# Moving the node sum and the router product to a bank of the V products, and splitting the next x earlier

## What was changed

- The sum and the router product leave the two task banks for `o_bank[0]`, one of the two banks of the products with V. The other tasks are numbered anew, so they take turns on the task banks without these two. The sum now waits until VectorE has scaled pair 2 out of that bank, and the V products of pair 4 (unit 10) wait until the router's chain on VectorE has read it.
- K group 3 goes ahead of the third O tile.
- The split of the next x starts in unit 5, step 2 (`XT_AT`), one quarter a step, and VectorE's part comes behind the step's logits and copy rather than ahead of them.
- The second half of unit 6 gets 2 chunks rather than 0, and unit 7 gets 2 a half rather than 3.

```diff
--- before.py
+++ after.py
@@ -31,6 +31,7 @@
 ACT_ROOT = (6, 2)
 DVE_ROOT = (6, 3)
 EXP_LEAD = 10
+XT_AT = {(5, 2): 0, (5, 3): 1, (6, 0): 2, (6, 1): 3}
 
 TOTAL_UNITS = 2
 DVE_COPIES = [4 * u + 3 for u in range(16) if u not in (5, 6, 7, 8)]
@@ -39,7 +40,7 @@
 
 TASKS = [
     ("V", 0), ("V", 1), ("V", 2), ("V", 3),
-    ("K", 2), ("O-", 0), ("O-", 1), ("Q", 3), ("O-", 2), ("K", 3),
+    ("K", 2), ("O-", 0), ("O-", 1), ("Q", 3), ("K", 3), ("O-", 2),
     ("O-", 3),
     ("Q+", 0), ("K+", 0), ("sum-", 0), ("S-", 0), ("route-", 0), ("S-", 1),
     ("Q+", 1), ("S-", 2), ("K+", 1), ("S-", 3),
@@ -47,7 +48,7 @@
 ]
 
 COST = {"sum-": 0.7, "route-": 0.1}
-HALF_SLOTS = [4, 4] * 2 + [3, 3] * 4 + [4, 0] + [3, 3] + [2, 1.5] + [3.3, 3.3] * 7
+HALF_SLOTS = [4, 4] * 2 + [3, 3] * 4 + [4, 2] + [2, 2] + [2, 1.5] + [3.3, 3.3] * 7
 
 AHEAD = [("Q+", 0), ("K+", 0), ("Q+", 1), ("K+", 1), ("Q+", 2)]
 
@@ -213,10 +214,9 @@
 
 
         EMPTIED = {0: -1, 5: 0, 7: 1, 8: 2, 9: 3, 11: 4, 13: 5, 15: 6}
-        bank_of = {}
-        for k, t in enumerate(TASKS):
-            bank_of[t] = k % 2
-        assert len(TASKS) % 2 == 0
+        in_p_bank = [t for t in TASKS if t[0] not in ("sum-", "route-")]
+        bank_of = {t: k % 2 for k, t in enumerate(in_p_bank)}
+        assert len(in_p_bank) % 2 == 0
 
         def done_by(b, task):
 
@@ -233,7 +233,7 @@
                 "M": (act_mixed, DT, i + 1 - DT),
             }[k]
 
-        order = TASKS
+        order = in_p_bank
 
         def bank_user_before(task, kind, kind_before):
 
@@ -254,6 +254,8 @@
                 return o_bank[AHEAD.index(task) - 2]
             if b == B and task[0] in ("O-", "S-"):
                 return (s_bank + t_bank)[task[1]]
+            if task[0] in ("sum-", "route-"):
+                return o_bank[0]
             return p_bank[bank_of[task]]
 
         def wo_home(b):
@@ -303,7 +305,9 @@
                 wait(eng, dve_pt, b, len(DVE_COPIES), 0)
             elif c == 0 and b == B and name == "S-":
                 wait(eng, dve_y, b, NT, 0)
-            elif c == 0:
+            elif c == 0 and name == "sum-":
+                wait(eng, dve_scaled, b, PAIRS, 3 if kind[2] else 0)
+            elif c == 0 and name != "route-":
                 wait_bank(eng, b, task, kind, kind_before)
             if name[0] in "QK":
                 which = "QK".index(name[0])
@@ -393,9 +397,11 @@
                                    att[:, u % 4, j, m * P:(m + 1) * P], ident[:, :])
             mm.then_inc(pe["turn"], 1)
 
-        def pe_pv(eng, b, pair):
+        def pe_pv(eng, b, pair, routed):
 
             g, bank = (pair % PAIRS) // 2, o_bank[pair % 2]
+            if routed:
+                wait(eng, dve_route, b, 4, 1 - 4)
             wait(eng, dve_scaled, b, PAIRS, pair - 1)
             wait(eng, dve_weight, b, PAIRS, pair + 1)
             for half in range(2):
@@ -444,7 +450,7 @@
                 for task, c in work[j]:
                     pe_chunk(eng, b, task, c, kind, kind_before)
                 if closes:
-                    pe_pv(eng, b, u // 2 - 1)
+                    pe_pv(eng, b, u // 2 - 1, u == 10 and has_prev)
 
 
         def act_task(eng, b, task, kind):
@@ -532,12 +538,13 @@
                         wait(eng, pe["K"], b, GROUPS, GROUPS)
                         wait(eng, ld_at, b, 16, 16)
                     eng.activation(xt[:, 0, j, :], stage[:, j, :], ACT.Copy).then_inc(act_at, 1)
-                if u == 6 and has_next:
-                    if j == 0:
+                if (u, j) in XT_AT and has_next:
+                    t = XT_AT[u, j]
+                    if t == 0:
                         wait(eng, pe["K"], b, GROUPS, GROUPS)
                         wait(eng, pe["Q"], b, GROUPS, GROUPS)
                         wait(eng, ld_xt, b, 16, 32)
-                    eng.activation(xt[:, 0, j, :], stage[:, j, :], ACT.Copy).then_inc(act_xt, 1)
+                    eng.activation(xt[:, 0, t, :], stage[:, t, :], ACT.Copy).then_inc(act_xt, 1)
                 r = HG * u + j
                 e = r + EXP_LEAD
                 exps = e >= 0 and ((attends and e < STEPS) or (has_next and e >= STEPS))
@@ -718,15 +725,16 @@
             has_prev, has_next, attends = kind
             work = plan(u, kind) if u >= 0 else [[]] * HG
             for j in range(HG):
-                if u == 6 and has_next:
-                    wait(eng, act_xt, b, DT, DT + j + 1)
-                    dve_low(eng, xt[:, 1, j, :], stage[:, j, :], xt[:, 0, j, :]).then_inc(dve_xt, 1)
                 r = HG * u + j
                 ahead = u + TOTAL_UNITS
                 if (attends and r + LEAD < STEPS) or (has_next and r + LEAD >= STEPS):
                     dve_logits(eng, b, r + LEAD)
                 if attends and r >= 0 and r in DVE_COPIES:
                     dve_turned(eng, b, r)
+                if (u, j) in XT_AT and has_next:
+                    t = XT_AT[u, j]
+                    wait(eng, act_xt, b, DT, DT + t + 1)
+                    dve_low(eng, xt[:, 1, t, :], stage[:, t, :], xt[:, 0, t, :]).then_inc(dve_xt, 1)
                 if j == 1 and ahead >= 0 and (attends if ahead < UNITS else has_next):
                     dve_total(eng, b, ahead)
                 if j == 3 and u >= 0 and u % 2 == 0 and attends:
```

## The program it belongs to

```python
x = _layernorm(x + _L0_gnn_ref(x, adj, adj, Wq, Wk, Wv, Wo), axis=-1)
x = _layernorm(x + _L1_gnn_ref(x, adj, router_w, router_b, expert_w, bn_gamma, bn_beta), axis=-1)

# layer 0, per head (hd = 32)
a = q @ k.T * scale + (adj + adj)        # (512, 512)
p = softmax(a)                           # rows that are all zero give 0
o = p @ v                                # then o @ Wo.T

# layer 1
scores = x.mean(axis=1) @ router_w + router_b
W = expert_w[argmax(scores)]
out = adj @ (x @ W)
# batch norm over all nodes of the graphs with the same expert, then relu
```

## Where the time went without the edit

| what | value |
|---|---|
| time, median of 3 runs | 2375.71 us (2373.45 to 2376.99) |
| span of the profiled execution | 2373.7 us |
| TensorE (PE) busy | 2191.6 us, 92% |
| VectorE (DVE) busy | 1677.4 us, 71% |
| ScalarE (ACT) busy | 1638.1 us, 69% |
| GpSimd (POOL) busy | 1747.5 us, 74% |
| chain that ended last | PE 69%, POOL 10%, DVE 9%, issue 4% |

### Its profile

How to read it: one execution, slowest core, us unless ns; L and a number is a source line. 1 busy time by engine, 2 the same in 40 slices (tenths; PEclk the granted TensorE clock), 3 DMA queues, 4 the chain that set the end, 5 groups by cost and what they waited for, 6 DMA issues and landing times.

```text
span 2373.7 us, 48551 instructions
## 1 busy us (share of the span) xinstructions
PE 2191.6 (92%) x14496; PEld 1704.6 (72%) x14496; DVE 1677.4 (71%) x4296; ACT 1638.1 (69%) x3876; POOL 1747.5 (74%) x3196
## 2 busy tenths in 40 slices
PE   5789999999999999999999999999999999998864
PEld 3557677777777777777777777777777777776653
DVE  4676868677676867767685867767686776867568
ACT  3676777676676767677676767767676766767357
POOL 3778878787777878777787878777787877777224
PEclk8889999999999999999999999999999999999987
DMA  5897574756657484665657475665747566564877
GB/s 178 270 289 222 156 228 135 252 150 185 192 159 222 140 259 133 201 189 178 194 151 244 139 234 157 193 195 154 227 141 254 140 186 197 175 198 143 319 279 288
DMA packets 212900, 471.60 MB, mean 199 GB/s; under 512 B 40800, under 2 KB 48992, under 8 KB 205856
## 3 DMA queue, kind: packets, MB, share of 16 engines
q1 hardware_dynamic: 211872, 467.45, 63.9%
q10 hardware_dynamic: 768, 1.05, 0.2%
HBM read 269.11 MB, written 65.01 MB: 141 GB/s over the span
## 4 chain that ended last, share of the span: by engine, by line
PE 69%; POOL 10%; DVE 9%; issue 4%; SPq 3%; DMA 2%; ACT 2%; ACTq 0%; POOLq 0%; DVEq 0%
PE t_bank L392 14%; PE p_bank L292 12%; PE p_bank L293 12%; PE p_bank L294 12%; PE o_bank L411 9%; PE s_bank L370 7%; POOL fold L785 5%; POOL fold L787 3%; POOL fold L792 2%; SPq L816 2%; DVE xt L645 1%; DMA qk_w<-qk_split 1%; DVE att L591 1%; PE o_bank L402 1%; DVE sup L645 0%
## 5 line engine op out<-in xcount | busy, mean ns | idle before, releaser
L785 POOL TENSOR_TENSOR fold<-att 128x256 f32<-128x256 f32 x1024 | 766.2, 748 | 348.0 <-DVE nmax L591 248.8
L591 DVE CUSTOM_DVE_ANT_0 att<-s_bank,adj_t 128x512 f32<-128x512 f32 x1024 | 693.7, 683 | 362.2 <-PE s_bank L370 361.6
L485 ACT ACTIVATE att<-att,nmax 128x512 f32<-128x512 f32 x1024 | 738.5, 722 | 165.3 <-POOL fold L785 158.8
L551 ACT ACTIVATE pt<-t_bank 128x512 f32<-128x512 f32 x832 | 490.6, 596 | 367.6 <-PE o_bank L411 252.5
L392 PEld LDWEIGHTS t_bank<-ident,att 128*128 128x128 f32 x4096 | 503.4, 142 | 192.4 <-issue 66.7
L392 PE MATMUL t_bank<-ident,att 128*128 128x128 f32 x4096 | 630.4, 277 | 11.7 <-ACT pt L551 7.0
L787 POOL TENSOR_TENSOR fold<-fold 128x128 f32<-128x128 f32 x1024 | 501.3, 490 | 80.3
L370 PE MATMUL s_bank<-k_stack,q_stack 128*128 128x512 f32 x1024 | 498.0, 487 | 62.7 <-DVE nmax L591 51.5
L792 POOL TENSOR_TENSOR fold<-fold 128x64 f32<-128x64 f32 x1024 | 356.5, 348 | 80.2
L370 PEld LDWEIGHTS s_bank<-k_stack,q_stack 128*128 128x128 f32 x1024 | 197.9, 193 | 82.0 <-DVE nmax L591 57.5
L411 PE MATMUL o_bank<-pt,v 128*32 128x256 f32 x4096 | 248.0, 383 | 3.6 <-issue 2.7
(11 more groups left out here) (371 smaller groups left out, 3689.8 us busy)
## 6 DMA issues: line engine op xcount, KB each, us to landing
q_stack<-qk_t SPq DMA_DIRECT2D x1024, 64.0 KB, 3.5
k_stack<-qk_t SPq DMA_DIRECT2D x1008, 64.0 KB, 2.0
qk_w<-qk_split SPq DMA_DIRECT2D x121, 512.0 KB, 5.3
slot_a<-expert_split SPq DMA_DIRECT2D x16, 2048.0 KB, 8.0
slot_b<-vo_split SPq DMA_DIRECT2D x15, 2048.0 KB, 7.8
slot_a<-vo_split SPq DMA_DIRECT2D x15, 2048.0 KB, 9.5
stage<-in_xT SPq DMA_DIRECT2D x16, 1024.0 KB, 5.7
adj_t<-in_adj SPq DMA_DIRECT2D x64, 256.0 KB, 7.9
```

The costliest lines, as they stand in the source:

```text
L485: eng.activation(att[:, u % 4, j, :], att[:, u % 4, j, :], ACT.Exp, bias=nmax[:, u % 4, j:j + 1], scale=-1.0, accum_out=rsum[:, u % 4, j:j ...
L551: eng.activation(pt[:, j, :, (u % 2) * P:(u % 2 + 1) * P], t_bank[r % 2][:, :].rearrange("p (m n) -> p m n", m=NT), ACT.Copy).then_inc(act ...
L591: eng.tensor_tensor_reduce(out=att[:, u % 4, j, :], in0=s_bank[r % 2][:, :], in1=adj_t[:, t, :], scale=-2.0, scalar=3.0e38, op0=ALU.add, o ...
L785: eng.tensor_tensor(fold1[:, :], a[:, 0:256], a[:, 256:512], ALU.add).then_inc(pool_fold1, 1)
```

## Expected

TensorE sets the pace inside a graph, except for waits around units 6 to 10. Of about 5.5 us a graph (3.8 + 1.7), 2.2 us over 15 graphs, about 33 us, come back: 2343 us, range 2318 to 2368.

## Timing with the edit

Change in run time: -0.86%.

The changed kernel takes 2354.33 us (median of 5 runs, 2352.13 to 2357.82), against 2375.71 us before: a ratio of 0.9914, with a 95% interval from 0.9901 to 0.9927, or 21.4 us less. The span of the profiled execution fell from 2373.7 to 2352.3 us, TensorE's busy time from 2191.6 to 2185.0 us, and its mean granted clock rose from 0.969 to 0.974.

The account below looks back on a forecast made before the run.

Parts of the forecast that it names:

- the bank: Second S tile waits for VectorE to empty the first S tile's bank: 11.3 us over roughly 12 graphs; alternating banks should help.
- the split and the clock: Units 6 to 10: moving the next x's split frees some 3.5 us at best; the fallen clock costs 1.7 us a graph.
- Where TensorE loses time in a graph: Units 6 to 10: waits for logits, next x and bank, 30.2 + 4.0 + 11.3 us, or 3.8 us a graph.
- The wait of the second S tile would mostly turn into another: Products with V must then wait for the router's chain, taking most of the 0.9 us by which TensorE comes earlier.
- 0.38 us of slack against 0.9 us gained: Router's chain ended at 1229.82 + 0.17 us, V products began at 1230.37 us; TensorE would come 0.9 us earlier.
- what the prediction feared: Slower case, chance 0.09: sum and V products wait over 1 us each, clock drops 1.7 us more; about 2388 us.
- The split and the clock would give most of 2.2 us a graph: Units 6 to 10: 2.2 us a graph counted for the whole change, not divided among its parts.
- three pieces of about 0.69 us and a wait of 1.51 us: VectorE's crowded stretch: moving the split frees these pieces and its wait for ScalarE, some 3.5 us at best.
- The fallen clock costs 1.7 us a graph: Behind the first stall: clock 0.97 over 9 us and 0.82 over 8 us, some 0.3 + 1.4 us more.
- Filling the two empty steps would keep TensorE going: Q+ chunks fill the two steps that had none, acting on TensorE's stalls; no separate size given.
- The sum would wait for VectorE's scaling: The sum now waits for VectorE's scaling; no expected size, over 1 us in the slower case.
- The sum of 33 us: Whole kernel: 2.2 us a graph over 15 graphs with both neighbours' work, about 33 us gained.

## Review

### Why the prediction was right on direction and range, and where its steps missed

The main cause of the measured 21.4 us is the new home of the sum and the router product. With it alone the kernel took 2361.0 us against 2374.5 us, 13.6 us less: the S tiles alternate banks, and the wait of the second S tile, 0.94 us a graph (11.3 us in 12 waits), is gone. The earlier split of the next x, with K group 3 ahead, gives the rest: alone it took 2366.8 us, 7.7 us less. That the time lay in the range is in part luck: the prediction granted the bank too little and the split and the clock too much, and these two errors have opposite signs. In what follows, "units 6 and 7" and "units 8 and 9" are the stretches between the products with V of units 6, 8 and 10, as means of 12 graphs where nothing else is said.

- **Where TensorE loses time in a graph.** The prediction put it in units 6 to 10, at three waits. For what the change reached that held: outside units 6 to 9 no stretch of a graph moved by more than 0.04 us. The waits for the next x and for the bank went; the largest, for logits, did not.
- **The wait of the second S tile would mostly turn into another: wrong.** The prediction read the wait of the V products as one for the end of the router's chain of four operations on VectorE, with 0.38 us of slack against 0.9 us gained. It is a wait for the first of them alone, the only one that reads the bank. That first operation ended at 1229.33 us in the trace before, 1.04 us ahead of the V products, slightly more slack than was needed. After the change they began at 1217.24 us, the first operation ended at 1217.16 us and the chain at 1217.82 us. Units 8 and 9 fell by 0.97 us, the whole wait. With the wait moved to the end of the chain, the kernel took 2362.6 us, 8.2 us more than the change, and units 8 and 9 16.86 us in place of 16.28 us, which is what the prediction feared.
- **The split and the clock would give most of 2.2 us a graph: right in direction, far too much.** The prediction did not divide its 2.2 us, but as it granted the bank little, about 2 us were left to these two. They gave 0.48 us (18.16 to 17.68 us in units 6 and 7). The prediction took the split to leave unit 6 and counted three pieces of about 0.69 us and a wait of 1.51 us as freed; but by the change's own table two of the four quarters stay in unit 6, and the pieces lie at 1198.59 to 1203.95 us, ahead of the 8 us from 1206 us in which it had read VectorE as full. It had seen that the third O tile would come later, and charged too little for that. VectorE's busy time in that stretch of one graph did not fall; it was 16.53 us before and 16.94 us after, 97% of the stretch, since an O tile with its statistics came in (0.68 + 0.69 + 0.18 us) and several operations took longer (the weights 0.99 us for 0.57 us, the first two tiles of x1 1.69 us for 1.22 us). TensorE's longest stall was not shortened but moved, from ahead of 1203.36 us (1.84 us, behind an O tile and a piece of the split) to ahead of 1196.20 us in the trace after (1.91 us, behind the weights, the root and x1). The wait for x went, and the wait for logits stayed: 30.2 us over 1700 us before, 28.4 us after. That VectorE's work sets most of this stretch is shown by taking work from it, at the full clock: with x1 scaled on a quarter of the columns VectorE had 0.66 us less to do in one graph and the stretch fell by 0.63 us; with the statistics taken over a quarter of the columns it had 0.80 us less and the stretch fell by about 0.6 us.
- **The fallen clock costs 1.7 us a graph: mis-sized.** The prediction read one graph, in which it had fallen, and priced the fall by the time spent below full speed. Before, 10 of 14 graphs had a mean of about 0.91 in units 6 and 7, after the change 6 of 14, and a graph with the fall was longer by only 0.56 to 0.57 us, because TensorE waits there for VectorE anyway: before the change the 4 graphs without the fall have a second stall for logits, of 0.64 to 0.76 us, which the 10 with it have not. So the clock gave 4/14 x 0.57 = 0.16 us a graph, and the schedule at full clock (17.75 to 17.44 us) the other 0.31 us. The Trainium skill says in "TensorE: Matmul & The Clock Gate", section "Part 1: The HAM clock gate", that the gate has two states, 1.2 and 2.4 GHz; by that the mean of 0.91 is a mix of both within the stretch, and the trace before agrees: the granted clock is 0.50 from 1206 to 1208 us and 1.00 from 1209 to 1211 us, and four transposes took 1.06 us at 1205.87 us and 0.60 us at 1210.69 us.
- **Filling the two empty steps would keep TensorE going: no gain.** With the chunks per step of before put back into the changed kernel, it took 2351.3 us, no longer than the change, and the clock stayed at 1.00 in units 6 and 7.
- **The sum would wait for VectorE's scaling: so, and small.** In one graph it began at 1205.58 us, 0.57 us behind the score product before it, where a next product usually follows by 0.31 us: 0.26 us. It grows when units 6 and 7 get shorter: with the chunks per step of before it came to 6.4 us over 12 graphs, and took back part of what was gained there.

The sum of 33 us for a measured 21.4 us thus had one term too low (the bank: 0.97 us gained, little granted) and one far too high (split and clock: 0.48 us gained, about 2 us granted).

### What to carry to other kernels

A wait is priced by the operation it names, so read the value waited for, not only the semaphore: waiting for the last of four short operations in place of the first cost this kernel 8.2 us. Where two engines are both nearly full, an idle time or a slow clock on one is worth only what the other leaves of it; sum the busy time of each engine between two fixed marks in the stretch before counting its waits as gain. And look at such a stretch in several graphs: one graph showed a clock that had fallen, four of 14 showed none.

### What the runs showed of the hardware that was not expected

A quarter of the columns did not make the scaling of x1 on VectorE four times shorter, nor even half. Cut from 512 columns to 128 in the changed kernel, it took 613 ns in the median against 718 ns, while in the last graph, where GpSimd had no work beside it, the same operation took 340 ns with 128 columns and 541 ns with 512. The rows of the kernel with 128 columns (operation, count, ns min/median/max, first and last start):

```profile
L755 DVE TENSOR_SCALAR x<-x,small x60: 334/613/897, 254.9 to 2132.4; 128x128 f32<-128x128 f32 x60
L755 DVE TENSOR_SCALAR adj_t<-adj_t,small x4: 340/340/347, 2212.4 to 2213.2; 128x128 f32<-128x128 f32 x4
```

The statistics behaved otherwise: 695 ns with 512 columns, 294 ns with 128, and the same beside GpSimd's folds (its additions over the probabilities) and in the last graph. The Trainium skill, "SBUF — State Buffer", section "Who interferes with whom", says that `tensor_scalar` on VectorE can enter modes that take a port pair shared with GpSimd, and that whichever issues first holds the pair for its whole instruction while the other is blocked. The trace of the kernel with 128 columns agrees in part. The first of two such operations, listed from 1193.43 us, took 0.89 us beside a fold of 0.72 us at 1193.52 us on GpSimd, and the second took 0.61 us beside one of 0.46 us at 1194.32 us. But by the listed starts the first operation came 0.09 us ahead of the fold, and it is the operation that was long; the profile's spans on GpSimd are rough. No run took the folds away in the middle graphs, so that they are the cause stays an inference. What the rows do show is that the time of this operation in such a stretch can't be worked out from its column count.
